# Regrouping the steps of a software-pipelined loop: first scores directly behind the attention sums, transposes behind them, value product behind the second scores

**Trace summary.** The page is one execution under the profiler, slowest core; times in us unless marked ns, Lnnn a source line. Parts: engine busy times, 40 slices in busy tenths (PEclk is TensorE's granted clock), DMA queues, the critical chain, the costliest instruction groups (busy, mean ns, idle before and its releaser), DMA issues.

```text
span 340.7 us, 15257 instructions; the slowest of 8 cores (338.0 to 340.7 us)
## 1 busy us (share of the span) xinstructions
PE 319.9 (94%) x6407; PEld 268.0 (79%) x6407; DVE 244.6 (72%) x565; ACT 216.7 (64%) x465; POOL 155.0 (45%) x233
## 2 busy tenths in 40 slices
PE   7878999999999999999999999999999988899993
PEld 7656888788888788887888887888878767578773
DVE  5657678678778678878778877777868476747565
ACT  2545776866876776876776885786675775353340
POOL 3602546624736534744543664562645352045232
PEclk9999999999999999999999999999999999999997
DMA  6102200120100120200011101012500000000000
GB/s 151 71 7 90 66 5 2 33 57 12 66 4 2 35 63 5 64 4 17 19 64 33 35 5 35 2 64 55 131 5 4 1 2 4 2 4 0 1 3 31
DMA packets 4535, 10.67 MB, mean 31 GB/s; under 512 B 652, under 2 KB 2004, under 8 KB 4468
## 3 DMA queue, kind: packets, MB, share of 16 engines
q1 hardware_dynamic: 3936, 9.33, 9.2%
q10 hardware_dynamic: 532, 0.37, 0.4%
HBM read 9.44 MB, written 0.26 MB: 28 GB/s over the span
## 4 chain that ended last, share of the span: by engine, by line
PE 84%; issue 5%; DVE 4%; ACT 3%; POOL 3%; POOLq 0%; DVEq 0%; ACTq 0%
PE banks L667 12%; PE banks L518 11%; PE banks L489 11%; PE banks L604 7%; PE banks L589 7%; PE banks L647 6%; PE banks L597 6%; PE banks L538 4%; PE banks L622 3%; PE banks L654 3%; PE banks L613 3%; PE banks L566 3%; PE banks L554 2%; PE banks L571 1%; PE banks L473 1%
## 5 line engine op out<-in xcount | busy, mean ns | idle before, releaser
L1383 DVE TENSOR_TENSOR scores_masked<-banks,causal 128x1024 f32<-128x1024 f32 x88 | 103.7, 1218 | 23.4 <-PE banks L489 21.5
L1780 POOL TENSOR_TENSOR ln_rstd<-ln_var_eps,minus_half 128x2 f32<-128x2 f32 x22 | 15.5, 706 | 73.9 <-DVE ln_var_eps L1403 73.7
L518 PE MATMUL banks<-scores_masked,v_padded 128*32 128x128 f32 x1408 | 45.4, 274 | 2.6 <-issue 2.2
L489 PE MATMUL banks<-phi_q_by_parity,phi_k 32*64 32x256 f32 (+1 forms) x1408 | 42.2, 334 | 2.5 <-ACT phi_q L1071 1.1
L667 PE MATMUL banks<-w_ffn,ff_feat 128*128 128x128 f32 x352 | 43.8, 276 | 0.4 <-ACT ff_feat L1136 0.4
L1054 ACT ACTIVATE lines_squares<-banks,b_qk 128x256 f32<-128x256 f32 x92 | 36.1, 474 | 9.7 <-PE banks L571 9.7
L667 PEld LDWEIGHTS banks<-w_ffn,ff_feat 128*128 128x128 f32 x352 | 41.3, 192 | 1.3 <-issue 0.6
L518 PEld LDWEIGHTS banks<-scores_masked,v_padded 128*32 128x32 f32 x1408 | 38.3, 110 | 4.2 <-issue 4.2
L1136 ACT ACTIVATE ff_feat<-banks,tables_by_feature 128x256 f32<-128x256 f32 x88 | 36.6, 479 | 4.8 <-PE banks L654 3.3
L489 PEld LDWEIGHTS banks<-phi_q_by_parity,phi_k 32*64 32x64 f32 x1408 | 27.7, 131 | 13.1 <-issue 3.9
L1071 ACT ACTIVATE phi_q<-banks 128x512 f32<-128x512 f32 x22 | 13.2, 598 | 35.2 <-PE banks L589 35.2
(11 more groups left out here) (155 smaller groups left out, 730.4 us busy)
## 6 DMA issues: line engine op xcount, KB each, us to landing
w_ffn<-packed_w_ffn SPq DMA_DIRECT2D x6, 512.0 KB, 4.1
layer_rows<-packed_layer_rows SPq DMA_DIRECT2D x5, 512.0 KB, 3.8
w_attn<-packed_w_attn SPq DMA_DIRECT2D x5, 256.0 KB, 2.5
x_in_tok<-x SPq DMA_DIRECT2D x4, 128.0 KB, 4.9
q_int<-packed_q_int SPq DMA_DIRECT2D x1, 384.0 KB, 5.8
q_bias_rows<-packed_q_bias SPq DMA_DIRECT2D x1, 384.0 KB, 7.0
layer_rows<-packed_layer_rows SPq DMA_DIRECT2D x1, 320.0 KB, 6.3
out<-x_tok SPq DMA_DIRECT2D x2, 128.0 KB, 1.8
```

What stands on the lines that cost most here:

```text
L489: return nc.tensor.matmul(P[where, g, CH * at:CH * at + CH * (halves.stop - halves.start)], k, q.rearrange("p h a i -> p (h a i)"), start= ...
L518: ins = nc.tensor.matmul(attn_bank(f)[to:to + 32, CH * s:CH * s + CH], VP[:, buf, s, 8 * f + 2 * g + par, :], SM[:, f, g, 1 - s, :, par, : ...
L1383: nc.vector.tensor_tensor(SM[:, f, 2 * pair:2 * pair + 2].rearrange("p g s h a i -> p g s (h a i)"), by_chunk_, MASK[:, :, :, :, :].rearra ...
```

**Old kernel.**

| | us |
| --- | --- |
| median of 3 runs (lowest to highest) | 341.29 (341.11 to 342.69) |
| the profiled execution, its own time | 342.46 |
| its span, slowest core (all cores) | 340.7 (338.0 to 340.7) |
| TensorE matmul busy | 319.9 (94% of the span) |
| VectorE busy | 244.6 (72%) |
| ScalarE busy | 216.7 (64%) |
| GpSimd busy | 155.0 (45%) |

**Reference program.**

```python
q, k, v = proj(Wq[l], bq[l]), proj(Wk[l], bk[l]), proj(Wv[l], bv[l])
Qp, Kp = _favor_phi(q, omega[l]), _favor_phi(k, omega[l])
...
scores = jnp.einsum('bhcim,bhcjm->bhcij', Qc, Kc)
scores = jnp.where(mask, scores, 0.0)
num = jnp.einsum('bhcij,bhcjd->bhcid', scores, Vc) + jnp.einsum('bhcim,bhcmd->bhcid', Qc, kv_pre)
den = scores.sum(-1) + jnp.einsum('bhcim,bhcm->bhci', Qc, ks_pre)
a = num / (den[..., None] + ATT_EPS)
a = jnp.einsum('bsd,de->bse', a, Wo[l]) + bo[l]
h1 = _layer_norm(out + a, g1[l], be1[l])
y = jax.nn.relu(jnp.einsum('bsd,df->bsf', h1, W1[l]) + bf1[l])
y = jnp.einsum('bsf,fd->bsd', y, W2[l]) + bf2[l]
out = _layer_norm(h1 + y, g2[l], be2[l])
```

**Patch.** On TensorE the first scores (`SC0`) and the state's part of the sums move directly behind the sums over own keys. The turns of `h1` (`HT`), of the layer's output (`XD`) and of the keys (`KT`) follow behind the first scores, in this order. The turn of the attention (`T`) now comes ahead of both halves of the first feed-forward product, whose high parts are placed together and whose low parts behind them. The value product (`VP`) moves from ahead of the second scores (`SC1`) to behind them and behind the turn `AT`. On ScalarE the copy of the attention sums goes ahead of the two copies of `h1`; on VectorE the addition of the values' bias goes behind the masks of the second scores. The banks of STEADY follow the new order. No operation is added or removed.

```diff
-STEADY = [("AVM", 1, (4, 5)), ("HT", 2, (6,)), ("KT", 0, (7,)), ("SC0", 0, (0, 1, 2, 3)), ("XD", 3, (6,)),
-          ("W1b", 2, (5,)), ("T", 1, (4,)), ("W1a", 2, (7,)), ("VP", -1, (6,)), ("SC1", 0, (0, 1, 2, 3)), ("AT", 1, (4,)),
-          ("QP", -1, (5,)), ("KP", -1, (7,)), ("W2", 2, (6,)), ("WO", 1, (4,)), ("LQK", -1, (0, 1, 2, 3)), ("KV", 0, (7,))]
+STEADY = [("AVM", 1, (4, 5)), ("SC0", 0, (0, 1, 2, 3)), ("HT", 2, (6,)), ("XD", 3, (5,)), ("KT", 0, (7,)),
+          ("T", 1, (4,)), ("W1b", 2, (6,)), ("W1a", 2, (7,)), ("SC1", 0, (0, 1, 2, 3)), ("AT", 1, (4,)), ("VP", -1, (5,)),
+          ("QP", -1, (6,)), ("KP", -1, (7,)), ("W2", 2, (5,)), ("WO", 1, (4,)), ("LQK", -1, (0, 1, 2, 3)), ("KV", 0, (7,))]
...
                 def layers(it):
                     if full_task(it - 1):
                         attend_chunks(it - 1)
-                    if full_task(it - 2):
-                        h1_by_feature(it - 2)
-                    if any_task(it):
-                        keys_by_token(it)
-                    if full_task(it - 1):
                         attend_state(it - 1)
                     if full_task(it):
                         scores(it, 0)
+                    if full_task(it - 2):
+                        h1_by_feature(it - 2)
                     if feeds(it - 3):
                         x_by_feature(it - 3)
+                    if any_task(it):
+                        keys_by_token(it)
...
-                    if full_task(it - 2):
-                        first_product(it - 2, "W1b", (2, 3))
-                        first_product_low(it - 2, "W1b", (2, 3))
                     if full_task(it - 1):
                         attention_by_token(it - 1)
                     if full_task(it - 2):
+                        first_product(it - 2, "W1b", (2, 3))
                         first_product(it - 2, "W1a", (0, 1))
+                        first_product_low(it - 2, "W1b", (2, 3))
                         first_product_low(it - 2, "W1a", (0, 1))
                     if it == 0:
-                        keep_warm(3, WARM_LATER)
-                    if any_task(it + 1):
-                        values(it + 1)
-                    if it == 0:
-                        keep_warm(2, WARM_LATER)
+                        keep_warm(5, WARM_LATER)
                     if full_task(it):
                         scores(it, 1)
                     if full_task(it - 1):
                         attention_by_feature(it - 1)
+                    if any_task(it + 1):
+                        values(it + 1)
...
+                    if full_task(it - 1):
+                        attn_copy(it - 1)
                     if full_task(it - 2):
                         h1_hi(it - 2)
                         h1_exact(it - 2)
-                    if full_task(it - 1):
-                        attn_copy(it - 1)
...
-                    if any_task(it + 1):
-                        values(it + 1)
...
                     if full_task(it):
                         mask(it, 1, 0)
                         mask(it, 1, 1)
+                    if any_task(it + 1):
+                        values(it + 1)
```

**Forecast.** The prediction took TensorE as the loop's bound, working almost without a gap. Its terms, -2.9 - 1.5 + 4.5 us, came to about 0, giving 341.4 us, with a range of 338.4 to 344.6 us.

**Effect.** The edit cost 8.9% of the run time.

| | before | after |
| --- | --- | --- |
| median | 341.31 us (341.11 to 342.69, 4 runs) | 372.95 us (372.18 to 374.16, 4 runs) |
| ratio, with its 95% interval | | 1.0889 (1.0849 to 1.0929) |
| span, slowest core | 340.7 us | 370.7 us |
| TensorE matmul busy | 319.9 us (94%) | 329.4 us (89%) |

The change made the kernel 31.6 us slower. The groups of the page after name one new idle time. The columns are line, engine, operation, names and shapes, count, then busy time and mean ns of one, then the idle time ahead of them and what ended it.

What follows compares the result with a forecast made beforehand.

Steps and rivals of the forecast that it cites:

- the sum: Whole kernel: the prediction's gains and costs added together, -2.9 - 1.5 + 4.5 us, about 0.
- the reading of VectorE's new order: VectorE in the loop: its normalisation would end at 176.29 us, after TensorE reached the output's turn; no bank wait was given.
- possible gain of up to 2 us at the loop's start: Start of the loop: some waits there may fall with the later value product, up to 2 us.
- The passages that were to pay 2.9 us: TensorE, into the state sums: one passage of about 0.17 us saved in some 17 iterations, 2.9 us at most.
- grouping was to save a little: TensorE, first feed-forward products: placing high and low products in groups saves little; no separate size given.
- The wait of the output's turn: TensorE, turn of the output: waits 0.2 to 0.5 us for its normalisation in some 14 iterations, 3 to 6 us.
- VectorE's chain did stay tied to the key-value sums: VectorE in the loop: its chain starts from the key-value sums, so it does not move up with TensorE.

**Why the prediction was wrong.**

**The main cause was not in the sum at all.** The change loses its time at a bank of PSUM. The second feed-forward product writes into the bank in which the value product lies until VectorE has added the values' bias. The change moved that addition behind two masks of 1.2 us each, so in the iteration traced TensorE was ready for the second feed-forward product 1.3 us before the addition was done. That wait stands in each of 17 iterations, 22.6 us in all. With nothing but the bank changed (the second feed-forward product and the out-projection trade theirs) the kernel took 347.81 us, against 372.95 us with the change and 341.31 us before. So 25.1 of the 31.6 us are the bank wait and what followed from it. What followed can be read from start to start: from the last projection product to the second feed-forward product it was 1.61 us, against 0.12 us with the other bank, and that product took 1.88 us and not 1.78. That is 1.59 us per iteration, and 16 iterations differ by 25.1 us. Before the change the two steps shared a bank as well (bank 6), but the bias was added ahead of the masks and the bank was empty 0.9 us before it was needed. With only the bias moved behind the masks in the kernel before, it took 384.85 us, against 342.64 us beside it. The place of one addition of 0.41 us on an engine that is busy 72% of the span decides over more than every reordering on TensorE.

**The step that failed** was the reading of VectorE's new order. The prediction followed VectorE where it feeds TensorE with data (normalised rows, masks) and counted the later value product as a possible gain of up to 2 us at the loop's start. It never followed the bank that VectorE empties, and so put this wait at nothing. The start of the loop got longer too: a turn there waits 1.7 us for the bias, and the first iteration took 13.6 us and not 12.3. All that was needed stood in the table of banks (value product and second feed-forward product in one bank) and in durations of the trace before: behind the second scores VectorE would need 2.35 us for two masks and 0.41 us for the bias, and TensorE, in the durations of before, 0.19 us for the attention's turn, 0.53 us for the value product and 0.79 us for the projections. As an estimate from these that is a wait of 2.76 - 1.51 = 1.25 us; 1.3 us was measured. By the Trainium skill, page "Perfetto Trace Analysis", section "Optimization Strategy", a gap that keeps repeating on the engine that should be saturated can mean that there isn't enough PSUM for the next tile. The trace agrees on the gap: the same 1.3 us stood ahead of the same line in 17 iterations. PSUM was dealt badly rather than too small, since an exchange of two banks took the gap away. The page "PSUM — Partial Sum Buffer" of the Trainium skill, section "PSUM bank collisions raise a hardware error", asks that accesses be guarded by bank and quadrant (simply by bank), not by address. The wait here is such a guard. No run here shows what happens without it.

**The passages that were to pay 2.9 us did not.** The prediction read 0.17 us per iteration out of the difference between state sums of 32 and of 16 matmuls. Where the state sums follow the attention sums directly, 32 of them take 0.60 us from start to start (measured with the other bank), and behind the turns they took 0.59 us before. So nothing was to be saved in this step; the difference of two counts of matmuls is no measurement of a passage. The Trainium skill's page "TensorEngine Tiling (Array Packing)", section "Key Properties", says that a change of tiling mode drains TensorE. The traces would fit a cost that falls on the step ahead of such a change. The turn of the keys takes 0.43 us where tiled matmuls no longer follow it, against 0.53 us before, and the value product 0.36 against 0.53. But other steps rose: the turns of `h1` and of the output by 0.08 us each, that of the attention sums by 0.13, the turn `AT` by 0.09, and the first feed-forward products, whose grouping was to save a little, from 1.60 to 1.73 us. In sum an iteration with 32 state sums took 12.53 us, against 12.28 us before without the gap told below. These traces don't tell how much of each rise is a passage and how much a wait too short to be listed.

**The wait of the output's turn was real but small.** It was put at 0.2 to 0.5 us per iteration. In the kernel with the other bank the turn starts 0.06 us behind the end of the normalisation, and the turn ahead of it takes 0.08 us longer than before, so the wait is at most that. TensorE reached it later than the sum said, because the 0.17 us were not saved. VectorE's chain did stay tied to the key-value sums, as predicted: from the start of those sums to the end of the normalisation it took 3.91 us both before and with the other bank.

**What the order itself costs** is what is left with the other bank, ratio 1.0127 (1.0059 to 1.0195), some 4 us (2 to 7). In its trace, 1.5 us of it lie in the first iteration, where a turn waits 1.8 us for the bias of the values and the clock falls behind it (0.50 from 18 to 20 us, 1.00 in the kernel before). Three of four later iterations took 12.43 to 12.55 us against 12.07 to 12.33 us. Every fourth took 13.2 us before and 12.67 to 12.98 us here, as a gap of 0.98 us in the attention sums, for which the profile shows no wait, is absent here; without this the order would look costlier by some 4 us. Why the gap is absent is not known. With the value product and its bias also put back ahead of the second scores and their masks the kernel took 350.64 us, and with the bias alone put back 356.26 us, so no form of the new order that was run is a gain. The excess of the last over the exchange of banks is not fully explained.

**What to carry to other kernels.**

When a step moves on an engine that empties accumulation banks, list for each bank who fills it next, and compare the new time of the emptying with the moment at which the filler is ready: an engine off the critical path can stop the one on it by a bank alone. Put the short operation that frees a bank ahead of long ones that don't, or give the next filler a bank whose reader is early. Try the exchange of two banks before judging an order; it costs nothing and here it was 25 us.

**What the hardware showed that was not expected.**

Waits of the same length did not cost the same. With only the bias moved behind the masks in the kernel before, TensorE waited 1.77 us ahead of the second feed-forward product; in some iterations the clock then fell to 1.2 GHz (granted clock 0.50), the 16 products took 3.35 us instead of 2.05, and the iteration took some 1.7 us more. In the changed kernel the wait was 1.32 us, the granted clock in the window of the wait traced (172 to 174 us) and in the next was 1.00, and no iteration in the middle of the loop took over 14.4 us. With only the bias moved, the slowest core's clock averaged 0.961, and 42 us were lost where the waits add up to 30.1 us; 7 of the 17 iterations with the wait took about 1.7 us more than the others, some 12 us in all. The Trainium skill, page "TensorE: Matmul & The Clock Gate", section "What's actually happening", says that the throttled state is the default and activity releases it; the trace agrees, since the clock fell behind waits and came back while TensorE was busy without a break (0.50, then 0.94 in the next window of 2 us). What makes one iteration fall and the next not is not settled by these runs.

The same happened at the start of the loop in the changed kernel, behind a wait of 1.67 us for the bias (windows of its slowest core):

```profile
14.00:16.00 2.00, 1.00 (x32) 0.77 (x32) 1.14 (x5) 0.00 (x0) 0.69 (x1) 1.00 0.00 0
16.00:18.00 2.00, 1.31 (x8) 1.34 (x9) 1.99 (x4) 0.06 (x1) 0.00 (x0) 0.76 0.04 8
18.00:20.00 2.00, 2.00 (x16) 1.78 (x15) 0.80 (x1) 1.17 (x3) 0.75 (x2) 0.50 0.00 0
```
